# Delta-rule attention layer on eight cores: 16x16 triangular inverses kept in on-chip memory, with VectorE shuffles and an in-place GpSimd substitution

### What is the reference?

```python
mixed = _causal_conv_silu(concat([q, k, v]), conv_weight)     # 4 taps
beta = sigmoid(b_gate); g = -exp(A_log) * softplus(a + dt_bias)
q = _l2norm(q) * K ** (-0.5); k = _l2norm(k)                  # 16 key heads, each for 2 of 32 value heads, K = V = 128
def step(S, xs):                                              # over the tokens of a sequence
    S = S * exp(g_t)
    pred = einsum("bhk,bhkv->bhv", k_t, S)
    delta = (v_t - pred) * beta_t
    S = S + einsum("bhk,bhv->bhkv", k_t, delta)
    o_t = einsum("bhk,bhkv->bhv", q_t, S)
x = rmsnorm(o * silu(z)) * (1 + norm_weight)
x = layernorm(x_in + x @ W_out)
# then: cross attention with a mask + layernorm, feed-forward + layernorm
```

### What was edited?

The diagonal blocks stay in the partitions where `AT` has them. GpSimd masks out and adds up each partition's own block (`own_blocks`, 5 operations), VectorE spreads each of 15 block rows over the 16 partitions of its block with a shuffle (`spread_rows`), and GpSimd substitutes in place, each partition holding one column of the inverse for all 8 matrices (`invert`, 30 operations as before, of 128 partitions x 120 down to 8 elements). GpSimd then writes the result in two halves (`V`), and the left half to `U` (4 copies); VectorE turns `V` into `T16` with one transpose (`turn_inverse`). TensorE waits for `t16_set` and `v_done` in place of DMAs. All DMAs over `a_scratch`, `t_scratch` and `u_scratch` are gone. In each step GpSimd now has own_blocks, spread_beta, invert, scale_w_out in this order. Ahead of the steps GpSimd waits for `low_set`, from VectorE, and builds two masks from it.

```diff
-            for cleared in (T64, T16[0], T16[1], U[0], U[1]):
+            for cleared in (T64, U[0], U[1]):
                 pool.memset(cleared[:], 0.0).then_inc(zeroed, 1)
...
+            pool.tensor_tensor(eye[:], eye16[:], L16[:, 0, BASE:Q], ALU.add).then_inc(eye_done, 1)
+            pool.wait_ge(low_set, 1)
+            pool.tensor_scalar(half_of[:, 0, :], low[:, 0:1].to_broadcast([P, BASE]), 1.0, None, ALU.add).then_inc(eye_done, 1)
+            pool.tensor_scalar(half_of[:, 1, :], low[:, 0:1].to_broadcast([P, BASE]), -1.0, None, ALU.mult).then_inc(eye_done, 1)
+            pool.wait_ge(eye_done, 3)
...
+            def own_blocks(f):
+
+                pool.wait_ge(at_done, f.it + 1)
...
+                for q in range(NQ):
+                    rows = slice(q * Q, (q + 1) * Q)
+                    last = pool.tensor_tensor(own[rows].rearrange("p h n t -> p h (n t)"), AT[f.par][rows, :, rows],
+                                              half_of[rows].rearrange("p (a n) t -> p a (n t)", a=1).to_broadcast([Q, HB, Q]), ALU.mult)
+                    last.then_inc(own_done, 1)
+                pool.wait_ge(own_done, NQ * (f.it + 1))
...
+                pool.tensor_tensor(blk[:], own[:, :, 0, :], own[:, :, 1, :], ALU.add).then_inc(blk_done, 1)
...
             def invert(f):
...
+                pool.tensor_copy(inv[:], eye[:].rearrange("p (a t) -> p a t", a=1).to_broadcast([P, HB, BASE])).then_inc(inv_open, 1)
+                pool.wait_ge(inv_open, f.it + 1)
+                for r in range(BASE - 1):
+                    n = BASE - 1 - r
+                    pr = prod[:, 0:HB * n].rearrange("p (h t) -> p h t", t=n)
+                    pool.wait_ge(rows_done, (BASE - 1) * f.it + r + 1)
+                    if r > 0:
+                        pool.wait_ge(inv_step, at + 2 * r)
+                    pool.tensor_tensor(pr, rowb[:, row_at[r]:row_at[r + 1]].rearrange("p (h t) -> p h t", t=n),
+                                       inv[:, :, r:r + 1].to_broadcast([P, HB, n]), ALU.mult).then_inc(inv_step, 1)
+                    pool.wait_ge(inv_step, at + 2 * r + 1)
+                    pool.tensor_tensor(inv[:, :, r + 1:BASE], inv[:, :, r + 1:BASE], pr, ALU.subtract).then_inc(inv_step, 1)
+                pool.wait_ge(inv_step, at + INV)
...
+                pool.tensor_tensor(V[:], inv[:].rearrange("p h (a t) -> p h a t", a=1).to_broadcast([P, HB, 2, BASE]),
+                                   half_of[:].rearrange("p (a n) t -> p a n t", a=1).to_broadcast([P, HB, 2, BASE]), ALU.mult).then_inc(v_done, 1)
...
+                for q in range(NQ):
+                    rows = slice(q * Q, (q + 1) * Q)
+                    pool.tensor_copy(U[f.par][rows, :, q * Q:q * Q + BASE], V[rows, :, 0, :]).then_inc(ul_set, 1)
+                pool.wait_ge(ul_set, NQ * (f.it + 1))
 
             def one(f, b, c, a):
+                if f is not None:
+                    own_blocks(f)
                 if a is not None:
                     spread_beta(a)
-                if b is not None:
-                    scale_w_out(b)
                 if f is not None:
                     invert(f)
+                if b is not None:
+                    scale_w_out(b)
...
             def x16(b):
 
-                pe.wait_ge(t_in, 16 * NQ * (b.it + 1))
+                pe.wait_ge(t16_set, b.it + 1)
...
+            def spread_rows(f):
+
+                dve.wait_ge(blk_done, f.it + 1)
+                if f.it >= 1:
+                    dve.wait_ge(inv_step, INV * f.it)
+                for r in range(BASE - 1):
+                    dve.stream_shuffle(rowb[:, row_at[r]:row_at[r + 1]].rearrange("p (h t) -> p h t", h=HB), blk[:, :, r + 1:BASE],
+                                       [r] * BASE + [BASE + r] * BASE).then_inc(rows_done, 1)
+
+            def turn_inverse(f):
+
+                dve.wait_ge(v_done, f.it + 1)
...
+                dve.transpose(T16[:], V[:].rearrange("p h n t -> p h (n t)")).then_inc(t16_set, 1)
...
                 if b is not None:
                     set_t16(b)
                 if f is not None and f.it == 0:
+                    spread_rows(f)
                     taps(f, 3)
...
                     set_x32(b)
                 if f is not None and f.it == 1:
                     taps(f, 3)
+                if f is not None and f.it > 0:
+                    spread_rows(f)
...
                         square_second(b)
+                if f is not None:
+                    turn_inverse(f)
                 if a is not None:
                     taps(a, 2)
```

More of the change, by code:

```diff
@@ L94, in attention @@
     NBLK = T // BASE
-    NBP = NBLK * HB
     Q = 32
     NQ = T // Q
-    INV = 2 * BASE
+    INV = 2 * (BASE - 1)
     NCONV, NPROJ = 4, 5
@@ L105, in attention @@
     XM = 3
-    a_dram = nc.dram_tensor("a_scratch", (NQ, HB, Q, Q), F32, kind="Internal").ap()
-    t_dram = nc.dram_tensor("t_scratch", (NQ, HB, BASE, BASE), F32, kind="Internal").ap()
-    u_dram = nc.dram_tensor("u_scratch", (NQ, HB, Q, Q), F32, kind="Internal").ap()
+    row_at = [sum(HB * (BASE - 1 - n) for n in range(r)) for r in range(BASE)]
     eg_dram = nc.dram_tensor("eg_scratch", (HV, TOK), F32, kind="Internal").ap()
@@ L155, in attention @@
         U = both("U", [P, HB, T])
-        T16 = both("T16", [P, HB, BASE])
+        T16 = sb("T16", [P, HB, Q])
+        V = sb("V", [P, HB, 2, BASE])
         T64 = sb("T64", [P, HB, 2 * Q])
[L158 to L161, removed]
+        own = sb("own", [P, HB, 2, BASE])
+        blk = sb("blk", [P, HB, BASE])
+        rowb = sb("rowb", [P, row_at[BASE - 1]])
+        inv = sb("inv", [P, HB, BASE])
+        prod = sb("prod", [P, HB * BASE])
+        eye = sb("eye", [P, BASE])
+        half_of = sb("half_of", [P, 2, BASE])
         L16 = sb("L16", [P, HB, Q])
@@ L186, in attention @@
             [sem(f"{n}{p}") for p in range(2)] for n in ("kq_ready", "vz_ready", "wo_ready", "eg_ready"))
-        blk_out, blk_in, inv_out, t_in, u_in = (sem(n) for n in "blk_out blk_in inv_out t_in u_in".split())
-        tails, consts, eg_opened, ones_done, zeroed, masked, halves, eye_done, diag_done, inv_step, wo_scaled = (
-            sem(n) for n in "tails consts eg_opened ones_done zeroed masked halves eye_done diag_done inv_step wo_scaled".split())
+        (tails, consts, eg_opened, ones_done, zeroed, masked, halves, eye_done, diag_done, own_done, blk_done, inv_open, inv_step, v_done, ul_set,
+         wo_scaled) = (sem(n) for n in (
+             "tails consts eg_opened ones_done zeroed masked halves eye_done diag_done own_done blk_done inv_open inv_step v_done ul_set "
+             "wo_scaled").split())
         (xt_done, taps_turned, beta_done, a_done, sum_open, wsum_done, wt_done, proj_done, z1_proj, kk_done, kq_done, qt_done,
@@ L200, in attention @@
              "u_copied xsq_done").split())
-        (xt_copied, chain, taps_ready, beta_out, ffn_chain, mem_ready, w_done, ssk_done, inv_done, at_done, mt_done, qeps_done, taps_done, xm_done, low_set, t0_set,
+        (xt_copied, chain, taps_ready, beta_out, ffn_chain, mem_ready, w_done, ssk_done, inv_done, at_done, mt_done, qeps_done, taps_done, xm_done, low_set, rows_done, t16_set, t0_set,
          t1_set, rhs_done, xg_done, xsq_second, var_done, fac_done, xg_scaled) = (sem(n) for n in (
-             "xt_copied chain taps_ready beta_out ffn_chain mem_ready w_done ssk_done inv_done at_done mt_done qeps_done taps_done xm_done low_set t0_set "
+             "xt_copied chain taps_ready beta_out ffn_chain mem_ready w_done ssk_done inv_done at_done mt_done qeps_done taps_done xm_done low_set rows_done t16_set t0_set "
              "t1_set rhs_done xg_done xsq_second var_done fac_done xg_scaled").split())
@@ L279, in load_w_out @@
                 sp.dma_start(wo[f.par][:], wo_rows[:, f.it * VH:(f.it + 1) * VH, :]).then_inc(wo_ready[f.par], 16)
[L281 to L320, removed]
@@ L332, in one @@
             def one(f, b, c, a):
-                if f is not None:
-                    blocks_out(f)
                 if a is not None and a.it == 0:
@@ L343, in one @@
                         load_feed_forward()
-                    inverses_in(f)
             sp.dma_start(x_sb[:], x.rearrange("b t d -> t b d")).then_inc(x_in, 16)
@@ L402, in scale_w_out @@
                                    .to_broadcast([P, VH, D]), ALU.mult).then_inc(wo_scaled, 1)
+            def own_blocks(f):
+                pool.wait_ge(at_done, f.it + 1)
+                if f.it >= 1:
+                    pool.wait_ge(blk_done, f.it)
+                if f.it >= 2:
+                    pool.wait_ge(wo_scaled, f.it - 1)
+                for q in range(NQ):
[4 more added lines that the diff above has]
+                pool.wait_ge(own_done, NQ * (f.it + 1))
+                if f.it >= 1:
+                    pool.wait_ge(rows_done, (BASE - 1) * f.it)
+                pool.tensor_tensor(blk[:], own[:, :, 0, :], own[:, :, 1, :], ALU.add).then_inc(blk_done, 1)
@@ L404, in invert @@
             def invert(f):
```

(43 more changed lines are left out.)

### What does the profiler show before the change?

The page is one execution under the profiler, slowest core; times in us unless marked ns, Lnnn a source line. Parts: engine busy times, 40 slices in busy tenths (PEclk is TensorE's granted clock), DMA queues, the critical chain, the costliest instruction groups (busy, mean ns, idle before and its releaser), DMA issues. The chain is left out here.

```text
span 328.2 us, 8114 instructions; the slowest of 8 cores (312.7 to 328.2 us)
## 1 busy us (share of the span) xinstructions
PE 279.8 (85%) x3066; PEld 226.9 (69%) x3066; DVE 222.4 (68%) x572; ACT 168.1 (51%) x455; POOL 117.9 (36%) x301
## 2 busy tenths in 40 slices
PE   7874989259998998996999989999988994998983
PEld 6664567248867876875788778778857764886852
DVE  0378399667996999794669939977995152042783
ACT  1452288414872694373547925854592282222633
POOL 8022287065508531790545054517507500000000
PEclk9898799759999999996999999999998996589999
DMA  6238381292138124502821174156122110000000
GB/s 157 91 69 274 82 306 18 37 273 63 24 51 293 21 37 137 193 15 37 265 79 21 20 221 121 26 133 212 28 29 69 15 20 2 2 0 0 3 0 32
DMA packets 60071, 28.51 MB, mean 87 GB/s; under 512 B 40800, under 2 KB 55552, under 8 KB 60032
## 3 DMA queue, kind: packets, MB, share of 16 engines
q1 hardware_dynamic: 59440, 27.80, 31.8%
q10 hardware_dynamic: 592, 0.20, 0.3%
HBM read 25.72 MB, written 2.26 MB: 85 GB/s over the span
## 5 line engine op out<-in xcount | busy, mean ns | idle before, releaser
L973 DVE SCALAR_TENSOR_TENSOR conv<-bank,taps_w,conv 128x254 f32<-128x254 f32 (+2 forms) x192 | 77.0, 468 | 5.7 <-ACT conv L763 5.4
L465 PE MATMUL bank<-xT,w_in 128*128 128x256 f32 x256 | 67.5, 411 | 8.1 <-DMA w_in<-L_attn_W_qkvz 6.0
L418 POOL TENSOR_TENSOR prod<-blk,inv 64x15 f32<-64x15 f32 (+7 forms) x120 | 32.7, 272 | 91.6 <-DMA blk<-a_scratch 82.9
L465 PEld LDWEIGHTS bank<-xT,w_in 128*128 128x128 f32 x256 | 49.5, 203 | 17.2 <-DMA w_in<-L_attn_W_qkvz 6.5
L763 ACT ACTIVATE conv<-bank,taps_w 128x256 f32<-128x256 f32 x62 | 25.9, 469 | 50.1 <-PE bank L465 50.1
L420 POOL TENSOR_TENSOR inv<-inv,prod 64x15 f32<-64x15 f32 (+7 forms) x120 | 35.5, 296 | 9.4
L470 PE MATMUL bank<-w_in,xT 128*128 128x512 f32 x64 | 33.0, 640 | 0.4 <-DVE conv L973 0.4
L776 ACT ACTIVATE mixed<-conv 128x512 f32<-128x512 f32 x32 | 20.0, 626 | 23.9 <-DVE conv L973 23.9
L632 PE MATMUL bank<-wo,xgT 128*128 128x256 f32 x128 | 29.7, 385 | 1.3 <-ACT xgT L819 1.3
L632 PEld LDWEIGHTS bank<-wo,xgT 128*128 128x128 f32 x128 | 23.7, 190 | 5.1 <-ACT xgT L819 2.1
L393 POOL TENSOR_TENSOR diag<-ident,beta 128x1024 f32<-128x1024 f32 x8 | 15.2, 1894 | 29.1 <-DVE W L983 26.7
(11 more groups left out here) (191 smaller groups left out, 499.1 us busy)
## 6 DMA issues: line engine op xcount, KB each, us to landing
w_in<-L_attn_W_qkvz SPq DMA_DIRECT2D x16, 512.0 KB, 6.3
w_in<-L_attn_W_qkvz SPq DMA_DIRECT2D x16, 256.0 KB, 4.3
egb<-eg_scratch SPq DMA_DIRECT2D x16, 256.0 KB, 6.7
wo<-L_attn_W_out SPq DMA_DIRECT2D x8, 512.0 KB, 7.7
a_scratch<-AT SPq DMA_DIRECT2D x32, 32.0 KB, 1.7
U<-u_scratch SPq DMA_DIRECT2D x32, 32.0 KB, 2.1
w2s<-L_ffn_w SPq DMA_DIRECT2D x1, 704.0 KB, 9.1
w1s<-L_ffn_w SPq DMA_DIRECT2D x1, 640.0 KB, 8.3
```

What stands on the lines that cost most here:

```text
L418: pool.tensor_tensor(pr, col, row, ALU.mult).then_inc(inv_step, 1)
L465: last = nc.tensor.matmul(bank[j % 2][:, i * TOK:(i + 1) * TOK], w_in[f.par][:, k, tile_of(j, i), :], xT[:, k, :], start=(k == 0), stop=(k ...
L973: dve.scalar_tensor_tensor(out=z[:, seqs, s:T], in0=y[:, seqs, 0:T - s], scalar=taps_w[:, TAPS - 1 - s, ch:ch + 1], in1=z[:, seqs, s:T], o ...
```

### What were the times without the change?

| what | value |
|---|---|
| time, median of 2 runs | 335.87 us (333.64 to 338.09) |
| profiled execution, time and span | 329.93 us, 328.2 us |
| spans of the cores | 312.7 to 328.2 us |
| granted TensorE clock, mean by core | 0.921 (core 7, the slowest) to 0.948 (core 1) |
| busy: PE, DVE, ACT, POOL | 85%, 68%, 51%, 36% of the span |
| 174 to 207 us, one step: PE, DVE, POOL busy | 31.41, 26.79, 14.37 of 33 us, clock 1.00 |
| 140 to 174 us, one step: PE, DVE, POOL busy | 30.57, 23.81, 15.72 of 34 us, clock 0.90 |
| DMA packets, of them under 512 B | 60071, 40800 |

### Did it help?

Slower: a run takes 3.3% more time than it did.

The changed kernel takes 343.97 us (median of 11 runs, 339.7 to 351.06) where the kernel before, timed beside it, takes 336.77 us (median of 10 runs). The ratio is 1.033 (95% interval 1.023 to 1.043): slower. A second comparison on another chip gave 340.60 us against 329.56 us, 1.035 (1.030 to 1.041). Forecast were 334 us and no change.

The account below looks back on a forecast made before the run. TensorE was taken to bound the kernel, busy 31.4 of 33 us in a step. The terms -7 + 3 + 3, less 1 us for fewer small DMA packets, gave 334 us, between 325 and 343 us.

Parts of the forecast that it names:

- the start: 3 us: Start of the kernel: GpSimd opens the decay table 3 us later, after `low` and two masks, so the first scan moves 3 us.
- 7 us for TensorE's wait for the inverses: TensorE's wait for returning inverses, 5.2 us in two steps, plus some 2 us of clock: about 7 us to win.
- nothing waits for the rest: VectorE's shuffles: 2.2 us a step stand in a gap of 1.93 us idle; nothing waits for what exceeds it.
- the shuffles: 15 added on VectorE, estimated at 2.2 us a step, standing in a gap where VectorE idles 1.93 us.
- the transpose of the inverse on VectorE: Added on VectorE in a stretch without a gap: 0.43 us charged fully, 3 us over 7 steps.
- the chain on GpSimd: GpSimd's 30 operations still take 11 us; begun at the shuffles, they end about a microsecond before VectorE wants the inverse.
- the strongest way to the slower side: GpSimd's chain ends 2 us late under the scan, VectorE stands still every step, TensorE's clock falls: 345 us.
- the sum: Whole kernel: -7 + 3 + 3, with 1 us off for fewer small DMA packets: 334 us, no change that matters.

### Why the kernel became slower and the prediction was wrong

The kernel is 3.3% slower by the ratio; its median is 343.97 us, where 334 us and no change were forecast and the range ended at 343 us; slower had been given a chance of 0.20. On the chip of the experiments the loss is 340.60 - 329.56 = 11.0 us.

**The main cause is where GpSimd's scaling of the output weights stands.** The change moved that 1.89 us operation from ahead of the inverse to behind it. In the tail the inverse ends only 1.4 us before VectorE's squares of `xg`, so two scalings lie on the squares, and VectorE stops: single squares took 1.97 to 2.00 us in place of 0.29 us. The variance stands behind the squares, ScalarE's square root and a copy behind the variance, and on core 7 TensorE waited 3.16 us for that copy in place of 0.46 us and then ran at a lower granted clock (0.52 in place of 0.83). With nothing but this order put back, and the last scaling held until VectorE had scaled `xg`, the kernel took 335.23 us where the changed one took 340.60 us, 5.4 us less, half of the loss; the stretch from the last scan to the end went from 99.5 to 94.1 us, and 93.0 us is what the kernel before has. So the gain lies in the tail: the last scan began at 234.9 us and at 234.6 us. Of the 5.4 us of the stretch, 3.2 us passed before the last inverse's first product began and 2.2 us after it. GpSimd's busy time was the same in both (177 us), so it is the place and not the amount of work. The order alone, without the hold of the last scaling, was not run.

The squares read two operands from on-chip memory, and so do the scan, the variance and the scaling of `xg`, which were stretched or stretched GpSimd's operations too; the convolution taps, which read one of their two from PSUM, take 468 ns on average in both kernels. The Trainium skill, "SBUF — State Buffer", section "Who interferes with whom", states that a VectorE instruction with two SBUF inputs contends with a GpSimd instruction that reads SBUF; its section "Summary: rules for kernel authors" states that the second one to issue then blocks until the first finishes. The traces agree: in one step a variance operation of 8 elements, which took 0.15 us with the order put back, started 1.24 us after GpSimd's scaling and ended 0.03 us after it (0.68 us). One record leaves the order open: in the kernel before a GpSimd operation of 0.6 us took 2.75 us though it is recorded as starting 0.04 us ahead of the scan.

Point by point:

- *Right, the start: 3 us.* It was said that the decay table would open 3 us later, since GpSimd first waits for `low` and builds two masks, and that the first scan would come as much later. The gap from ScalarE's exponential to the table went from 0.15 to 3.19 us, the first scan from 24.1 to 27.2 us on average. With the table opened first, the changed kernel took 337.29 us, 3.3 us less.
- *Right as a mechanism, overcounted as a gain: 7 us for TensorE's wait for the inverses, 5.2 us and 2 us of clock.* It is gone on every core. Before, the three cores with a wait of over 3 us in the step around 150 us took 32.0, 33.5 and 33.6 us for that step; the changed kernel takes 29.1 us there on the same cores. But the other five had waited at most 0.33 us in that step, and over the whole span the wait was 4.0 us on average of the eight cores, while every core paid the new costs. TensorE's waits for `L16` rose from 1.6 to 7.4 us on core 7, and those for the 32x32 transposes from 2.6 to 8.2 us. From the first to the eighth scan the cores without a lowered clock went from 194.9 to 206.7 us before to 206.3 to 208.8 us after: the fast cores lost the most, and the three slowest of the kernel before (0, 4 and 7) lost 0.6 to 3.3 us where they were to win.
- *Right in size, wrong in "nothing waits for the rest": the shuffles.* The 15 shuffles were put at 2.2 us a step, in a gap; they take 17.4 us in 8 steps, 2.2 us each. In the steps that also quantise weights the transpose behind them comes late, and TensorE waits 1.6 to 2.2 us for it. With one shuffle in place of 15 the kernel took only 1.6 us less.
- *Undersized: the transpose of the inverse on VectorE.* It takes the 0.43 us that was charged, 3 us over the steps. Done once only, the kernel took 4.2 us less, part of it in the tail, where fewer squares were stretched in that run. The 0.43 us are also not alone: before `L16` VectorE waits 0.3 us for GpSimd, and its variance takes 0.68 in place of some 0.2 us under the scaling.
- *Missed by 1 to 2 us: the chain on GpSimd.* The inverse, begun at the shuffles, was to end a microsecond before VectorE wants it. VectorE waited for it instead, 0.3 to 1.1 us in four steps on core 7, 3.4 us in all. The scan does what was feared of it: in six of the eight steps one of GpSimd's last products took 2.0 to 2.3 us under the scan, 0.2 us alone. That was part of the strongest way to the slower side, with VectorE waiting 2 us in every step and 345 us for the kernel. That 345 us is near the measured time is in part luck, since the waits were a quarter of that and the largest loss came elsewhere.
- *The step that failed: the sum left out the reordering of GpSimd's work.* The scaling stands behind the inverse in the diff, but GpSimd was priced only by when its chain ends, and not by what its long operations stand on top of. The scan that holds GpSimd up was named, the reverse case was not. It is worth 5.4 us. With it the same sum gives 334 + 5.4, about 339 us, inside the range and still only 3.4 us of loss. Without the 7 us of gain as well it would give 10.4 us, near the 11.0 us measured; that is an estimate from the sum, and no run shows it.

The single gains, 5.4, 3.3, 4.2 and 1.6 us, add up to 14.5 us, more than the 11.0 us lost; they overlap, as the stretched squares in the tail show. The first two were not run together, so that they leave 2.3 us to VectorE's own work is a sum, not a measurement.

### What carries over to other kernels?

When a change reorders an engine's queue, price every long operation that moves by what runs on the other engine at its new place, in the tail too, where the pipeline's usual neighbours are missing, and follow what stands behind the operation that is held up, over all engines. For VectorE and GpSimd look for operations with two operands in on-chip memory: a 1.9 us operation on one can hold a 0.3 us operation on the other for its whole length. And taking a wait out of one step of some cores is worth less than it looks when every core pays for it in every step.

### What did the runs show of the hardware?

- A VectorE square of 128x128 took 1.97 to 2.00 us under a GpSimd `tensor_tensor` of 128x1024, 0.29 us alone. The hold goes both ways: GpSimd products of 8 to 24 elements a partition took 2.0 to 2.3 us under a VectorE scan of 2.3 us, 0.21 to 0.23 us alone.
- After TensorE had stood still for 3.16 us its granted clock over the next 11 us was 0.52, where it was 0.83 over the same work after a wait of 0.46 us.
- GpSimd's cost went by elements per partition and not by partitions: `own`, 32x256, took 720 ns (median), `V`, 128x256, 729 ns (mean). Masking the blocks in four operations of 32 partitions kept GpSimd busy for 3.5 us in each step (28.2 us in 8 steps).
- The shuffles, down to 8 elements a partition, followed each other at 0.1 to 0.2 us; a `LOAD_MASK_SELECT` of 0.01 to 0.02 us stands before each, within that time.
